# The experts' gathers: five tiles of x ahead instead of twelve, and one more stored tile before each of fifteen result gathers

**Trace summary.** How to read it: one execution, slowest core, us unless ns; L and a number is a source line. 1 busy time by engine, 2 the same in 40 slices (tenths; PEclk the granted TensorE clock), 3 DMA queues, 4 the chain that set the end, 5 groups by cost and what they waited for, 6 DMA issues and landing times. The chain is left out here.

```text
span 1101.7 us, 19030 instructions
## 1 busy us (share of the span) xinstructions
PE 944.6 (86%) x5522; PEld 697.2 (63%) x5522; DVE 673.7 (61%) x2043; ACT 547.0 (50%) x1371; POOL 474.0 (43%) x613
## 2 busy tenths in 40 slices
PE   7959998997989999399999999969977589999554
PEld 4636554655766667277777676658854489998431
DVE  5756675773969797477777676513557443333137
ACT  5548876783424243467777677502222145554220
POOL 6013663445787879221233232531100544445364
PEclk9989998998999999689999999989987689999675
DMA  7748656425686769797777877366770244456244
GB/s 243 195 159 244 192 162 165 148 84 198 220 294 233 254 240 333 233 229 204 199 205 195 221 201 193 103 157 218 241 242 7 73 122 134 135 131 134 86 119 124
DMA packets 148022, 200.21 MB, mean 182 GB/s; under 512 B 21370, under 2 KB 89753, under 8 KB 147922
## 3 DMA queue, kind: packets, MB, share of 16 engines
q1 hardware_dynamic: 136162, 175.36, 52.1%
q0 software_dynamic: 6048, 16.52, 6.1%
q10 hardware_dynamic: 5712, 7.13, 2.2%
HBM read 121.37 MB, written 77.46 MB: 180 GB/s over the span
## 5 line engine op out<-in xcount | busy, mean ns | idle before, releaser
L975 DVE CUSTOM_DVE_ANT_0 a_sm<-a_sc,keep_mask_qk 128x512 f32<-128x512 f32 (+3 forms) x256 | 118.2, 482 | 65.9 <-PE a_sc L891 63.8
L708 DVE CUSTOM_DVE_ANT_0 rope_x<-a_sc,keep_mask_qk 128x512 bf16<-128x512 f32 (+3 forms) x256 | 112.2, 487 | 57.2 <-PE a_sc L603 51.0
L963 ACT ACTIVATE a_probs<-a_sm,a_neg 128x512 f32<-128x512 f32 (+3 forms) x256 | 140.1, 551 | 8.6 <-DVE a_neg L975 8.6
L1809 POOL DMA_INDIRECT ex_y<-an,keep_ids x78 | 74.4, 954 | 145.4 <-POOLq L61 75.1
L890 PE MATMUL a_sc<-a_ka,a_qa 128*128 128x512 f32 (+3 forms) x256 | 97.1, 380 | 25.6 <-POOL a_ka L872 20.1
L872 POOL CAST a_ka<-a_ka 64x512 fp32r<-64x512 f32 x64 | 38.9, 608 | 179.5 <-DMA a_qa<-qs 178.5
L1266 POOL TENSOR_TENSOR rope_rot<-rope_wqkv 128x512 f32<-128x512 f32 x64 | 94.3, 1490 | 32.4 <-DVE rope_wqkv L1331 32.4
L896 PE MATMUL a_tp<-keep_ident,a_probs 128*128 128x128 f32 x640 | 105.5, 282 | 0.0
L1943 DVE COPY ex_w<-keep_w 128x514 f32 x78 | 33.8, 433 | 103.1 <-ACT ex_hid L1893 84.8
L1857 PE MATMUL ex_hb<-ex_xT,ex_w 128*128 128x128 f32 x624 | 87.2, 285 | 10.4 <-DVE ex_xT L1945 9.2
L1868 PE MATMUL ex_yb<-keep_o_w,ex_hid 128*128 x312 | 84.1, 394 | 11.2 <-issue 10.2
(11 more groups left out here) (266 smaller groups left out, 2094.1 us busy)
## 6 DMA issues: line engine op xcount, KB each, us to landing
a_qa<-qs SPq DMA_DIRECT2D x128, 128.0 KB
ks<-rope_rot SPq DMA_DIRECT2D x48, 256.0 KB, 3.1
qs<-rope_rot SPq DMA_DIRECT2D x48, 256.0 KB, 2.1
ye<-ex_ysb SPq DMA_DIRECT2D x78, 128.0 KB
rope_qm<-qs SPq DMA_DIRECT2D x64, 128.0 KB
rope_km<-ks SPq DMA_DIRECT2D x64, 128.0 KB
qs<-rope_qm SPq DMA_DIRECT2D x32, 256.0 KB, 2.6
vs<-rope_vout SPq DMA_DIRECT2D x16, 512.0 KB, 3.3
```

The source lines that it names most:

```text
L708: return dve.tensor_tensor_reduce(out=junk[:, JUNK[qb]:JUNK[qb] + n], in0=src, in1=c.mask_qk[:, S - n:S], scale=1.0, scalar=-3e38, op0=ALU ...
L963: act.activation(probs[:, h % PR, rows(qb)], sm[:, h % SM, rows(qb)], ACT.Exp, bias=neg[:, h % 2, qb:qb + 1], scale=-1.0, accum_out=sums[: ...
L975: return dve.tensor_tensor_reduce(out=sm[:, h % SM, rows(qb)], in0=src[:, 0:n], in1=c.mask_qk[:, S - n:S], scale=-1.0, scalar=3e38, op0=AL ...
```

**Starting point.**

| what | value |
|---|---|
| time, median of 3 runs | 1113.61 us (1113.42 to 1114.74) |
| the profiled execution: its time, its span | 1103.64 us, 1101.7 us |
| first gather of x, last gather of x | 862.24 us, 1006.01 us |
| a tile in the steady stretch | 1.98 us (copies of L1945 at 1007.77 and 1009.75 us) |
| gathers without a wait between them | one each 1.25 us (1009.11, 1010.36 us) |
| last product with the bias added (L1960) | 1097.95 us |
| granted clock of TensorE, 960 to 1000 us and 1020 to 1030 us | 1.00 and 0.50 |
| DMA queues of kind instruction, over the kernel | 47 packets with 0.77 MB, 53 packets with 0.43 MB |

**Task.**

```python
aff = jax.nn.softmax(an @ router_w + router_b, axis=-1)
topv, topi = jax.lax.top_k(aff, K_ACT)                       # K_ACT = 3
gates = jnp.sum(jax.nn.one_hot(topi, E_R) * topv[..., None], axis=-2)
h = gelu(jnp.einsum('bsd,edh->besh', an, re_w1) + re_b1)     # 256 -> 256
routed = jnp.einsum('bse,besh,ehd->bsd', gates, h, re_w2) + jnp.einsum('bse,ed->bsd', gates, re_b2)
return shared + routed + an + attn_out
```

**Modification.** The gather of x for tile n is issued once tile n - 5 is transposed; before, it was tile n - 12, which is all that the ring allows. Of the 18 gathers of results that may run beside the tile loop, the first three wait as before, and each of the other fifteen waits for one more stored tile than the one ahead of it. SyncE adds 18 to the counter of stored tiles after the last one, so that the waits end for any number of tiles.

```diff
--- before.py
+++ after.py
@@ -1771,7 +1771,7 @@
     a = Alloc(nc, "ex")
     with a.stack:
         MC = FF // P
-        XR, YR, RING = 12, 4, 10
+        XR, YR, RING, AHEAD = 12, 4, 10, 5
         FREE = RING - XR // TOPK
         ADDS = TOPK + 1
         y = a.sb("y", [P, RING, TOPK, D])
@@ -1805,7 +1805,7 @@
         @block.gpsimd
         def _(pool):
             for n in range(NT):
-                ge(pool, turned, n - XR + 1)
+                ge(pool, turned, n - AHEAD + 1)
                 pool.indirect_dma_start(out=xg[:, n % XR, :], out_offset=None, in_=t["an"],
                                         in_offset=bass.IndirectOffsetOnAxis(ap=c.ids[:, n:n + 1], axis=0)).then_inc(gathered[n % XR], 16)
 
@@ -1818,6 +1818,9 @@
                     pool.wait_ge(turned, NT)
                 ge(pool, summed, ADDS * (i - RING + 1))
                 for k in range(TOPK):
+                    if 0 < i < FREE:
+                        pool.wait_ge(ye_done, tiles + (TOPK * (i - 1) + k + 1))
+                        pool.nop(nofuse=True)
                     pool.indirect_dma_start(out=y[:, i % RING, k, :], out_offset=None, in_=t["ye"],
                                             in_offset=bass.IndirectOffsetOnAxis(ap=c.slots[:, k, i:i + 1], axis=0))\
                         .then_inc(fetched[i % RING], 16)
@@ -1833,6 +1836,7 @@
                 if n >= 2:
                     sp.wait_ge(stored[(n - 2) % YR], 16 * ((n - 2) // YR + 1))
                     sp.nop(nofuse=True).then_inc(ye_done, 1)
+            sp.nop(nofuse=True).then_inc(ye_done, TOPK * FREE)
             for i in range(TILES):
                 sp.wait_ge(summed, ADDS * (i + 1))
                 sp.dma_start(out[i // SB, P * (i % SB):P * (i % SB) + P, :], c.base[:, i, :]).then_inc(out_s, 16)
```

**Predicted.** The prediction took the tile loop to run at 1.98 us a tile except for two stalls beside unspaced gather bursts; -6, -15 and 0 to +2 summed to about -20, giving 1093 us, between 1082 and 1109.

**After the run.** Faster: a run takes 1.9% less time than it did.

The changed kernel takes 1090.17 us (median of 10 runs, 1087.49 to 1094.14), the kernel before 1113.52 us (10 runs beside it, 1101.62 to 1115.10): a ratio of 0.981, with a 95% interval from 0.9779 to 0.9841. It is faster, by 23.4 us between the medians. The profiled executions are only 13.3 us apart (spans of 1101.7 and 1088.4 us), because the profiled one of before was among the quickest of its kind. The 13.3 us can be placed; what makes most executions of before another 10 us longer is taken up at the end of the experiments. Ratios leave out runs over 1.5% above the fastest of their kernel, so they need not be the quotient of the two medians.

What follows compares the result with a forecast made beforehand.

Steps and rivals of the forecast that it cites:

- The total: Whole kernel: -6 at the start, -15 at the end, 0 to +2 in the tail, about -20 us, giving 1093 us.
- The start of the loop: First burst of x gathers: about eight still go out quickly, then one a tile; 4 to 8 us back.
- the only gap that was counted: First burst: copies of two neighbouring tiles stand 10.6 us apart instead of 1.98, some 8 us lost.
- The end of the loop: Result burst begins at tile 73 instead of 67, past the stalled tiles; 10 to 19 us back, likely 15.
- The second half of that step: Result burst: gathers after the first nine are paced by stores, so a stalled loop holds them back too.
- its strongest rival: Second stall moves to tiles 73 to 78 at full size, last thirty gathers 10 us later: 1118 us; slower given 0.10.
- The reading of the cause: Both bursts: ScalarE and VectorE start late because their instruction fetches, or their stores, wait behind gather traffic.
- The tail: After the last transpose: seventh token tile's gathers about 7 us later, some 53 us as before; 0 to +2 us.

**Why the total came out right and two of its steps did not.**

**What made the kernel faster.** The main cause is that GpSimd no longer sends gathers out in long unpaused rows while TensorE, ScalarE and VectorE work on tiles. During such a row (one gather each 1.25 us) what TensorE hands over reaches ScalarE and VectorE late (in the changed kernel a product that ends at 1015.13 us in the trace is taken up at 1026.79) and the tile loop nearly stands still; at one gather each 1.98 us nothing is late (beside the steady stretch ScalarE takes up a product 0.03 us after its end in the trace). It is shown three ways. With the order of the kernel before and only fills of a spare buffer put between the gathers, so that they came 1.97 us apart and GpSimd was even busier, ten tiles at the end of the loop took 19.8 us instead of 39.3, and the kernel 0.9819 of its time. With twelve needless gathers put in a row into the middle of the loop, a stall arose where there had been none and the span grew by 17.3 us. With the row of gathers kept and their bytes cut to 16 a row, the stall stayed (39.4 us for the ten tiles).

**The total.** Predicted were 1093 us, measured 1090.17 us, by the medians 23.4 us less; the two profiled executions differ by 13.3 us. The prediction's sum was 20 us less: 6 from the start of the loop, 15 from its end, 0 to 2 lost in the tail. The traces give 10.0, 6.6 and 2.6, in all 14.0, of which 0.7 were lost again because the changed kernel came to its first gather later. So the sum was too large between executions like those that were profiled, and that it meets the medians within 3 us is in part luck: some 10 us of their difference come from the spread of the kernel before, for which the prediction had no term.

**The start of the loop: right direction, undersized.** The forecast was that thinner traffic gives back 4 to 8 us of the first stall. It gave back 10.0 us (26.9 us from the first gather to the copy of tile 6 became 16.9), and with the shorter run-ahead alone just as much (16.3 us). Nine gathers still go out unpaused, but then the row ends, and the stall stays short. Of the 10.0 us, 7.2 lie between tiles 3 and 4, the only gap that was counted; the rest lies in the tiles around it.

**The end of the loop: this step failed.** The forecast was 15 us, since the row of result gathers would begin at tile 73, past the tiles at which the engines had stalled. The traces give 6.6 us (39.3 us for ten tiles became 32.7). The stall isn't tied to tiles. It followed the row of gathers to tiles 74 and 75, and with the shorter run-ahead alone it was there in full size, 40.5 us for the ten tiles. The second half of that step held: a loop that stands still stores nothing, so the new waits broke the row after eleven gathers (1011.89 to 1024.40), and the stall ended, though after eleven gathers and not the nine that were forecast. Here the two halves of the change work against each other: GpSimd turns to the results seven tiles later, and so the first eight of the fifteen waits find their tiles stored already. The forecast had named as its strongest rival that the stall only moves, at full size, for 1118 us; it did move, and only the waits that still bit kept it from full size. With the waits alone, and x twelve tiles ahead as before, the ten tiles took 24.2 us, and the kernel 1090.29 us, 0.9865 (0.9817 to 0.9913) of the kernel before, whose median beside it was 1105.86 us. The whole change took 1090.17 us, 0.981 (0.9779 to 0.9841). So these runs don't show that the shorter run-ahead adds anything to the waits: it saves 10.1 us up to tile 6 (27.0 less 16.9) and costs 8.5 us in the last ten tiles (32.7 less 24.2).

**The reading of the cause: wrong.** The prediction took the late starts for instruction fetches or stores that wait behind gather traffic. Instruction packets were rare: one in the 24 us of the second stall of the kernel before, none in the 24 us of its first, and four in 24 us of the kernel whose gathers were spaced by fills, where nothing stalled. And a row of gathers that moved 0.21 MB instead of 2.34 MB in those 24 us held the loop up as long.

The Trainium skill states for such transfers (DMA: Bandwidth & Descriptors, SWDGE vs HWDGE vs iDMA) that GpSimd's own cores write their descriptors into rings, one pair for each DMA operation. The traces agree as far as they reach: GpSimd spends mostly 0.94 to 0.95 us on a gather of 128 rows with 1 KB and with 16 bytes a row alike.

**The tail: about right.** Forecast were 0 to 2 us more, because the gathers of the seventh token tile now stand behind the fifteenth paced one. The tail grew by 2.6 us (52.7 to 55.3), a little more. It is now set by the gathers, 37.0 us from the first of the last thirty to the last (1041.92 to 1078.95), and VectorE waits 9.5 us in all for their data. Before, VectorE set it: a row of twelve unpaused gathers ran beside the first bias products, VectorE stood idle for 14.66 us until it added the first of them (5.56 us now), and GpSimd in turn had to stop for 2.36 us. So the change took away a delay here too and paid for it: the last thirty gathers begin 8.8 us after the last tile instead of 0.2, take 2.3 us less, and the kernel ends 3.7 us sooner behind the last of them (9.5 us instead of 13.2).

**Not settled.** Whether TensorE's products are finished late or only their signals arrive late stays open, since the ends of matmuls are modelled. Whether it is GpSimd's work of issuing so many gathers or the many small pieces of them in the DMA engines that does it is open too, as each gather had 128 rows in every run. No run shows at which pace between one gather each 1.25 us and one each 1.97 us it sets in, nor what makes executions of the kernel before spread from 1101.62 to 1115.10 us, a good part of the gain by medians; its medians beside the experiments were 1105.86 and 1113.76 us.

**What to carry to other kernels.**

Where GpSimd gathers beside a loop in which TensorE hands work to other engines, let the gathers come no faster than the loop uses them: pause each behind a tile of progress instead of letting the ring's depth allow a burst. A limit on run-ahead alone only moves the burst, and a wait paces only while what it waits for has not already happened, so count how far the awaited counter is ahead when the waits begin. And when engines start late with their inputs done, look for what a third engine does at a high rate at that moment, and put it into a quiet stretch to see whether the stall comes along.

**What the runs showed of the hardware that was not expected.**

- Gathers of 128 rows issued by GpSimd one each 1.25 us delay what TensorE hands to ScalarE and VectorE: in the changed kernel a product was taken up 11.7 us after its end in the trace, at the end of a wait of 8.74 us; at one gather each 1.98 us one was taken up 0.03 us after it. What ScalarE hands to TensorE and VectorE in the same burst takes 0.14 us.
- The delay depends on the number and pace of the gathers, not on their bytes (39.4 us for ten tiles with 16 bytes a row, 39.3 us with 1 KB), and not on how busy GpSimd is (19.8 us for ten tiles with GpSimd working 1.82 of each 1.97 us).
- It grows with the row: beside the last ten tiles five unpaused gathers cost 4.4 us (24.2 less 19.8), eleven 12.9 us (32.7) and eighteen 19.5 us (39.3), or 20.7 us when they began at tile 73 (40.5); fifteen in the middle of the loop cost 17.6 us.
- It showed in the tail as well: in the kernel before the first bias product was added 6.6 us after TensorE had started on it, beside twelve unpaused gathers, and in the changed kernel after 0.7 us. Later in the tail the gathers come each 1.25 us and VectorE's additions keep their pace; there each product is made ahead of its use, so whether it is late was not measured.
